# A delta-rule recurrence: half of its working tile moves into PSUM, and the leaf scatters go first

## The chip, the cores and the metric

One core of a Trainium2 chip. Five engines run side by side and meet at semaphores: TensorE (PE), VectorE (DVE), ScalarE (ACT), GpSimd (POOL) and SyncE (SP), which issues DMAs. SBUF tiles have 128 partitions. PSUM has eight banks of 128 x 512 fp32; TensorE writes only there, GpSimd can't reach it. The metric is the device time of one execution in microseconds. Everything is fp32.

## The reference

```python
x = x + kda(layernorm(x)) + moe(layernorm(x))        # x: 2048 tokens x 256
# kda, 16 heads, 128 channels each, state St 128 x 128 per head:
def step(St, inp):
    kt, qt, vt, at, bt = inp
    Sk = einsum('bhij,bhj->bhi', St, kt)
    err = Sk - vt
    Sn = at[..., None] * St - (bt[..., None] * err)[..., None] * kt[:, :, None, :]
    ot = einsum('bhij,bhj->bhi', Sn, qt)
    return (Sn, ot)
# moe: 16 experts, 4 per token, hidden 448: silu(x Wg) * (x Wu) Wd, weighted sum
```
k, q, v come from projections with a causal convolution of 4 taps and Silu; the output is layer-normed per head, gated and projected.

## The kernel before

Four phases: the norm, the projections (spilled to DRAM), the recurrence with the experts, and the output. All of the change lies in `recurrence_phase`, which runs from about 697 to 3412 us of the span (first and last `leafm` product).

The recurrence goes through 64 chunks of 32 tokens. In a chunk, `z` (128 channels x 16 heads x 32 tokens) holds the errors that k meets, and `zq` the same sums for q. `z_init` fills both from TensorE's sums over the old state (`bank_z`, two banks) times running decays `prec`, and subtracts v from `z`. Then the triangular system within the chunk is solved:
- Four leaves of 8 tokens. `leaf(i)` on VectorE goes through 7 tokens; at each it multiplies the later rows' coefficients `leafm` with the token's `z` (`tmp<-leafm,z`) and adds the product to the later tokens (`z<-z,tmp`). Each of the 14 instructions waits for the one before by `link`. Widths fall from 16 x 7 = 112 elements to 16.
- Between the leaves three levels: VectorE scales `z` into `uc`, TensorE turns it (`level_turn`), ScalarE copies the turned tile to SBUF (`turned`), TensorE multiplies with `gram` (`level_sum`), VectorE adds (`level_k`, and `level_q` for `zq`).
- At the end `uc` of all 32 tokens is turned into `utc`; with it and the new chunk's cross products `z_cross` completes the sums for the next `z_init`.

The sums over pairs and fours of tokens (`smalls`) are needed by q only and run one chunk late: GpSimd's `finish` makes `us` from `z`, TensorE turns (`small_turn`) and sums (`small_sum`), VectorE adds. `finish` also makes `wk` = `z` x `kqd`. The state gets `utc` x `kn` added (`state_sum`, `state_add`), is scaled on ScalarE (`scale_state`, four parts) and turned for the next chunk (`state_turn`, `turned_state`, four parts of four heads). `prepare` on GpSimd makes the decays and spans of the next chunk. `experts(q, b, c, slot)` puts a piece of expert work into four slots of each chunk on each engine. In the first 8 chunks there is none.

`grams_of` on SyncE's queue takes the products of k with k and q, which must become matrices of blocks on a diagonal, through DRAM: written once (`gram_dram`), scattered by 16 DMAs into other DRAM tensors, some in single elements, then loaded as `leafm`, `gram`, `kqd` and `grams`. `leaf_matrix` multiplies `leafm` with the decays at the end of the chunk before its own.

The order on each engine is written out by hand in its `chunk`, and no engine overtakes within its queue. The banks: `bank_z` two, `bank_t` turned tiles, `bank_c` level sums, `bank_p` small and k products, `bank_up` two state turns and the fours, `bank_gate` and `bank_y` the experts. `z` and `zq` are two SBUF buffers each, by the chunk's parity.

## Time and profile before

| | |
|---|---|
| time before, median of 3 runs | 3719.63 us (3681.04 to 3721.76) |
| the profiled execution's own time | 3688.82 us |
| its span, first to last instruction | 3686.9 us |
| granted TensorE clock over the span | 0.863 |
| PE, DVE, ACT, POOL busy | 2907.7, 2925.5, 1565.4, 1921.9 us |

The rows of durations, here and below, are of that one profiled execution. "Busy" of an engine leaves out its waits. In a row of a group the number behind x is how many instructions, then their busy time, the mean of one in ns, and the engine's idle time just before them with what ended it.

### The profile page before, as it was taken

How to read it: one execution, taken by the hardware profiler on the slowest of the kernel's cores; microseconds unless marked ns; L12 is line 12 of the kernel's file. 1: busy time of each engine (PE TensorE's matmuls, PEld its weight loads, DVE VectorE, ACT ScalarE, POOL GpSimd, SP SyncE). 2: the span in 40 equal slices, each digit the busy share in tenths (PEclk: the TensorE clock that was granted, in tenths of full speed). 3: DMA queues.
4: the chain of work that ended last, by engine and by line, in shares of the span. 5: the costliest groups of instructions: out<-in, count | busy, mean ns of one | idle time of the engine just before them, and what ended most of it. 6: DMA issues, size and time to landing. Idle time of an engine off the chain costs nothing. (4 is left out here: it accounts for less than half of the span.)

```text
span 3686.9 us, 65550 instructions
## 1 busy us (share of the span) xinstructions
PE 2907.7 (79%) x17728; PEld 2290.9 (62%) x17728; DVE 2925.5 (79%) x7427; ACT 1565.4 (42%) x3670; POOL 1921.9 (52%) x2792
## 2 busy tenths in 40 slices
PE   6999998466677777787778777777777787777799
PEld 3888887344456666566566566656556665666466
DVE  3888887788888888787888788878788887888455
ACT  3666665233333333333334333333333333333465
POOL 1555555577756655555655446545454555555222
PEclk8999999677788888888888889888888878888899
DMA  8454454544455555555555555555555555555654
GB/s 320 147 171 147 138 171 146 150 115 119 126 182 155 158 142 141 156 169 154 155 145 147 162 153 148 143 155 141 141 146 153 176 149 156 141 145 170 213 191 137
DMA packets 545233, 578.23 MB, mean 157 GB/s; under 512 B 253440, under 2 KB 461568, under 8 KB 524288
## 3 DMA queue, kind: packets, MB, share of 16 engines
q1 hardware_dynamic: 472944, 307.07, 27.7%
q0 software_dynamic: 18528, 140.79, 13.3%
q10 hardware_dynamic: 53424, 126.51, 11.2%
q8 instruction: 135, 2.21, 0.3%
q14 instruction: 202, 1.65, 0.2%
HBM read 421.63 MB, written 156.84 MB: 157 GB/s over the span
## 5 line engine op out<-in xcount | busy, mean ns | idle before, releaser
L1372 DVE TENSOR_TENSOR z<-z,tmp 128x112 f32<-128x112 f32 (+8 forms) x1984 | 634.2, 320 | 71.8 <-DVE tmp L1369 3.5
L1369 DVE TENSOR_TENSOR tmp<-leafm,z 128x112 f32<-128x112 f32 (+6 forms) x1792 | 550.0, 307 | 79.2 <-issue 18.1
L414 DVE SCALAR_TENSOR_TENSOR st<-bank,cw,st 128x256 f32<-128x256 f32 x1152 | 463.0, 476 | 95.1 <-ACT st L380 95.1
L908 POOL TENSOR_TENSOR us<-z,suf 128x256 f32<-128x256 f32 x64 | 48.3, 754 | 702.2 <-DVE uc L1369 702.1
L1014 PE MATMUL bank<-cst,uc 128*128 128x128 f32 x512 | 125.4, 336 | 322.7 <-DVE uc L1369 322.7
L971 PEld LDWEIGHTS bank<-xn,wblk 128*112 128x112 f32 x2688 | 360.0, 198 | 29.7 <-issue 16.9
L345 PE MATMUL bank<-xn,w 128*128 x1536 | 358.8, 383 | 23.3 <-DVEq L400 23.3
L1061 PE MATMUL bank<-kn,utc 128*128 128x512 f32 x512 | 324.6, 769 | 51.9 <-DVE z L1428 51.8
L971 PE MATMUL bank<-xn,wblk 128*112 128x128 f32 x2688 | 359.6, 292 | 0.0
L821 POOL TENSOR_TENSOR decay<-decay,inb 128x64 f32<-128x64 f32 (+5 forms) x390 | 299.5, 768 | 115.2 <-DVE leafm L1369 89.6
L435 POOL TENSOR_TENSOR st<-st,sg 128x768 f32<-128x768 f32 x129 | 233.2, 1808 | 240.4 <-ACT sg L369 240.4
L345 PEld LDWEIGHTS bank<-xn,w 128*128 128x128 f32 x1536 | 291.9, 190 | 68.6 <-issue 23.4
L1256 ACT ACTIVATE state<-state,tot 128x128 f32<-128x128 f32 x1024 | 312.8, 388 | 43.3 <-DVE state L1372 22.4
L1044 PEld LDWEIGHTS bank<-inb,stateT 128*128 128x128 f32 x2080 | 312.3, 238 | 27.1 <-issue 21.6
L1044 PE MATMUL bank<-inb,stateT 128*128 128x64 f32 x2080 | 307.6, 320 | 21.4 <-issue 21.4
L1026 PE MATMUL bank<-gram,uts 128*128 128x256 f32 x512 | 202.9, 508 | 130.5 <-ACT uts L1190 127.3
L1014 PEld LDWEIGHTS bank<-cst,uc 128*128 128x128 f32 x512 | 71.4, 168 | 359.7 <-DVE uc L1369 359.5
L1220 ACT ACTIVATE xn<-bank 112x256 f32<-112x256 f32 x168 | 64.4, 384 | 488.2 <-PE bank L971 487.5
L1051 PE MATMUL bank<-cross,utc 128*128 128x256 f32 x520 | 234.4, 628 | 43.2 <-ACT utc L1190 43.2
L380 ACT ACTIVATE st<-bank,chs,cw 128x256 f32<-128x256 f32 x384 | 188.7, 560 | 181.7 <-PE bank L345 181.7
L803 POOL TENSOR_TENSOR kb<-inb,nb 128x512 f32<-128x512 f32 x66 | 84.6, 1282 | 312.5 <-PE bank L985 304.5
L352 PE MATMUL bank<-xn,w 128*128 x1024 | 241.9, 378 | 0.0
(175 smaller groups left out, 6053.1 us busy)
## 6 DMA issues: line engine op xcount, KB each, us to landing
spill<-st SPq DMA_DIRECT2D x136, 640.0 KB, 7.1
inb<-spill ACTq DMA_DIRECT2D x66, 1024.0 KB, 5.0
leafm<-leaf_dram SPq DMA_DIRECT2D x65, 896.0 KB
gram<-g_dram SPq DMA_DIRECT2D x130, 256.0 KB, 7.8
grams<-gq_dram SPq DMA_DIRECT2D x65, 384.0 KB
nb<-betas ACTq DMA_DIRECT2D x66, 256.0 KB, 5.5
ospill<-ob ACTq DMA_DIRECT2D x66, 256.0 KB, 2.4
kqd<-kqd_dram SPq DMA_DIRECT2D x65, 256.0 KB
```

Source lines behind the costliest of these rows:

```text
L345: mm = pe.matmul(taps_ps[h % 2][i], w3[i][:, k, cols], xn3[:, k, bass.ds(b * BLK, HALO + BLK)], start=(k == 0), stop=(k == KT - 1))
L352: mm = pe.matmul(gates_ps[h % 2][:, i - A_], w3[i][:, k, cols], xn3[:, k, bass.ds(b * BLK + HALO, BLK)], start=(k == 0), stop=(k == KT - 1))
L414: ins = dve.scalar_tensor_tensor(out=acc, in0=taps_ps[h % 2][i][:, tap:tap + BLK].rearrange("p (c t) -> p c t", c=CPP), scalar=cw[:, w0:w0 ...
L435: pool.tensor_tensor(kqv, kqv, sg3[h % 2], ALU.mult).then_inc(silu_done.sem, 1)
L821: ins = pool.tensor_tensor(column(decay, j)[:, :, 1:], column(decay, j + 1), al[:, :, j + 1:j + 2].broadcast_to([P, NM, n]), ALU.mult)
L971: mm = pe.matmul(bank[0:FP, (2 * x + f) * P:(2 * x + f + 1) * P], wbuf[i][:, lo:lo + FP], xgT[:, k * P:(k + 1) * P], start=(k == 0), stop= ...
L1044: pe.matmul(bank_z[h // 8][:, (h % 8) * 64:(h % 8 + 1) * 64].rearrange("p (x t) -> p x t", x=2), stT[:, h * D:(h + 1) * D], kq3(c)[:, :, h ...
L1051: mm = pe.matmul(bank_z[g // 2][:, (g % 2) * 256:(g % 2 + 1) * 256], utc[:, g * P:(g + 1) * P], cross[:, g * 256:(g + 1) * 256], start=Fal ...
L1061: pe.matmul(bank_z[g % 2][:], utc[:, g * P:(g + 1) * P], kn[:, g * 512:(g + 1) * 512], start=True, stop=True).then_inc(s_mm.sem, 1)
L1256: ins = act.activation(own, own, ACT.Identity, scale=tot[c][:, h:h + 1])
L1369: return dve.tensor_tensor(o, x, y, ALU.mult)
L1372: return dve.tensor_tensor(o, x, y, ALU.add)
```

## The change

The part of z for k lives in a PSUM bank. `bank_up` is renamed `bank_k` and holds, through the chunk, what the SBUF tile `z[c]` held: `z_init` writes there, leaves, levels and `uc` read and write there. When the last leaf is done ScalarE copies the bank once into `z[c]` (`z_copy`) for GpSimd's `finish` and for the small turns of the next chunk; `z_init` waits for that copy (`zs_cp`) and no longer for `wk`. `zq` stays in SBUF.

The bank's former users move: all four state turns use the two banks `bank_z`, behind the scaling of parts 2 and 3, and the fours use `bank_p` after the pairs have been read, so `small_turn`, `small_sum` and `smalls` are cut in two, the second half (`fours_turn`, `turned_fours`, `fours`) standing at the chunk's end.

On SyncE's queue the single-element leaf scatter goes right behind the other leaf scatters, the one count of all scatters becomes three (`leaf_spread`, `gram_spread`, `gq_spread`), and each load waits for its own.

```diff
-    bank_gate, bank_up, bank_y = ps[5], ps[6], ps[7]
+    bank_gate, bank_k, bank_y = ps[5], ps[6], ps[7]
...
                     n = LEAF - 1 - j
                     sp.dma_start(flat(leaf_dram, COL[j], (n, NM), (1, n)),
                                  flat(gram_dram, j * ROW + j + 1, (LEAF * (ROW + 1), NM), (1, n))
-                                 ).then_inc(scattered.sem, 16)
-                for o in range(2):
-                    for x in range(2):
-                        diagonal(g8_dram, (2 * o + x) * P, o * 16 * (ROW + 1), 8, x, 4 * P, HROW, H)
-                for x in range(2):
-                    diagonal(g16_dram, x * 2 * GP, 0, 16, x, 2 * P, HROW, H)
-                for i, k in ((2, 4), (1, 2)):
-                    diagonal(gq_dram, i * 2 * GP, 0, k, 1, 2 * P, 2 * k * (ROW + 1), H * CH // (2 * k))
+                                 ).then_inc(leaf_spread.sem, 16)
                 with nc.allow_non_contiguous_dma(reason="single elements of a diagonal"):
                     sp.dma_start(flat(leaf_dram, COL[LEAF - 2], (1, NM), (1, 1)),
                                  flat(gram_dram, (LEAF - 2) * (ROW + 1) + 1, (LEAF * (ROW + 1), NM), (1, 1))
-                                 ).then_inc(scattered.sem, 16)
+                                 ).then_inc(leaf_spread.sem, 16)
+                for o in range(2):
+                    for x in range(2):
+                        diagonal(g8_dram, (2 * o + x) * P, o * 16 * (ROW + 1), 8, x, 4 * P, HROW, H, gram_spread)
+                for x in range(2):
+                    diagonal(g16_dram, x * 2 * GP, 0, 16, x, 2 * P, HROW, H, gram_spread)
+                sp.wait_ge(leaf_spread.sem, leaf_spread.at(r, 16 * LEAF_PARTS))
+                if m is not None:
+                    sp.wait_ge(u_ready.sem, u_ready.at(m, 0))
+                sp.dma_start(leafm[c][:], flat(leaf_dram, 0, (0, P), (1, LM))).then_inc(leaf_in[c], 32)
+                for i, k in ((2, 4), (1, 2)):
+                    diagonal(gq_dram, i * 2 * GP, 0, k, 1, 2 * P, 2 * k * (ROW + 1), H * CH // (2 * k), gq_spread)
+                with nc.allow_non_contiguous_dma(reason="single elements of a diagonal"):
                     sp.dma_start(flat(gq_dram, 0, (2 * P + 1, HT // 2), (1, 1)),
                                  flat(gram_dram, CH + 1, (2 * (ROW + 1), HT // 2), (1, 1))
-                                 ).then_inc(scattered.sem, 16)
+                                 ).then_inc(gq_spread.sem, 16)
                     sp.dma_start(flat(kqd_dram, 0, (1, HT), (1, 1)),
-                                 flat(gram_dram, CH, (ROW + 1, HT), (1, 1))).then_inc(scattered.sem, 16)
-                sp.wait_ge(scattered.sem, scattered.at(r, 16 * SCATTERS))
+                                 flat(gram_dram, CH, (ROW + 1, HT), (1, 1))).then_inc(gq_spread.sem, 16)
+                sp.wait_ge(gram_spread.sem, gram_spread.at(r, 16 * GRAM_PARTS))
                 if m is not None:
-                    sp.wait_ge(u_ready.sem, u_ready.at(m, 0))
                     sp.wait_ge(c_mm.sem, c_mm.at(m, 0))
-                    sp.wait_ge(wk_ready.sem, wk_ready.at(m, 0))
-                sp.dma_start(leafm[c][:], flat(leaf_dram, 0, (0, P), (1, LM))).then_inc(leaf_in[c], 32)
                 sp.dma_start(gram[c][:, 0:4 * P], flat(g8_dram, 0, (4 * P, P), (1, 4 * P))).then_inc(gram_in[c], 16)
                 sp.dma_start(gram[c][:, 4 * P:8 * P].rearrange("p (q n) -> p q n", q=4),
                              flat(g16_dram, 0, (2 * P, P), (GP, 4), (1, P))).then_inc(gram_in[c], 16)
+                sp.wait_ge(gq_spread.sem, gq_spread.at(r, 16 * GQ_PARTS))
+                if m is not None:
+                    sp.wait_ge(wk_ready.sem, wk_ready.at(m, 0))
                 sp.dma_start(kqd[c][:], flat(kqd_dram, 0, (0, P), (1, HT))).then_inc(kqd_in[c], 32)
                 if m is not None:
                     sp.wait_ge(cs_mm.sem, cs_mm.at(m, 2))
                              flat(gq_dram, 0, (2 * P, P), (GP, 6), (1, P))).then_inc(gq_in[c], 32)
...
 
                 pool.wait_ge(uts_mm.sem, uts_mm.at(m, 2))
-                pool.wait_ge(u_ready.sem, u_ready.at(m, 4))
+                pool.wait_ge(zs_cp.sem, zs_cp.at(m, 1))
                 pool.tensor_tensor(blocks(us[:, 0:256], 2), halves(z[c][:], 2, 0), blocks(suf[2][c][:], 2), ALU.mult)
...
             def state_turn(m, g):
 
-                pe.wait_ge(st_scaled.sem, st_scaled.at(m, g + 1))
-                if g == 0:
-                    pe.wait_ge(cs_used.sem, cs_used.at(m, 0))
-                elif g == 1:
-                    pe.wait_ge(st_cp.sem, st_cp.at(m, 1))
+                if g < 2:
+                    pe.wait_ge(st_scaled.sem, st_scaled.at(m, g + 3))
                 else:
-                    pe.wait_ge(s_ready.sem, s_ready.at(m, 4))
-                bank = bank_up if g < 2 else bank_z[g - 2]
+                    pe.wait_ge(st_cp.sem, st_cp.at(m, g - 1))
+                bank = bank_z[g % 2]
                 for x in range(4):
                     mm = pe.transpose(bank[:, x * P:(x + 1) * P], st[:, (4 * g + x) * D:(4 * g + x + 1) * D], ident)
                 mm.then_inc(st_mm.sem, 1)
...
+            def fours_turn(r):
+
+                pe.wait_ge(cs_used.sem, cs_used.at(r, 1))
                 for g in range(2):
...
-            def small_sum(r, c, turns):
-
-                pe.wait_ge(gq_in[c], turns)
-                for part, bank in ((0, bank_p), (1, bank_up)):
-                    pe.wait_ge(uts_cp.sem, uts_cp.at(r, part + 1))
-                    for g in range(4 * part, 4 + 2 * part):
-                        mm = pe.matmul(bank[:, (g % 4) * P:(g % 4 + 1) * P], uts[:, g * P:(g + 1) * P],
-                                       grams[c][:, g * P:(g + 1) * P], start=True, stop=True)
-                    mm.then_inc(cs_mm.sem, 1)
+            def small_sum(r, c, part):
+
+                pe.wait_ge(uts_cp.sem, uts_cp.at(r, part + 1))
+                for g in range(4 * part, 4 + 2 * part):
+                    mm = pe.matmul(bank_p[:, (g % 4) * P:(g % 4 + 1) * P], uts[:, g * P:(g + 1) * P],
+                                   grams[c][:, g * P:(g + 1) * P], start=True, stop=True)
+                mm.then_inc(cs_mm.sem, 1)
...
-                    state_turn(m, 0)
 
                     level_turn(m, 2, u16, 2)
                     level_sum(m, 2, c, 2, 2)
+                    small_turn(m, rc, kn_cp.at(m, 4))
+                    experts(q, b, c, 2)
+                    state_turn(m, 0)
                     state_turn(m, 1)
-                    small_turn(m, rc, kn_cp.at(m, 4), st_cp.at(m, 2))
-                    experts(q, b, c, 2)
                     if b or c or q is not None:
-                        small_sum(m, rc, (n if c == 0 else n + 1) * 32)
+                        pe.wait_ge(gq_in[rc], (n if c == 0 else n + 1) * 32)
                     else:
-                        small_sum(m, 0, 32)
+                        pe.wait_ge(gq_in[0], 32)
+                    small_sum(m, rc if b or c or q is not None else 0, 0)
                     state_turn(m, 2)
                     state_turn(m, 3)
 
                     level_turn(m, 3, u8[1], 1)
                     level_sum(m, 3, c, 1, 1)
+                    fours_turn(m)
                     z_state(r, rc)
+                    small_sum(m, rc if b or c or q is not None else 0, 1)
                     level_turn(m, 4, uc, 4)
...
-                copy(stT[:, g * 512:(g + 1) * 512], (bank_up if g < 2 else bank_z[g - 2])[:]).then_inc(st_cp.sem, 1)
+                copy(stT[:, g * 512:(g + 1) * 512], bank_z[g % 2][:]).then_inc(st_cp.sem, 1)
...
+            def z_copy(m, c):
+
+                act.wait_ge(wk_ready.sem, wk_ready.at(m, -1))
+                act.wait_ge(u_ready.sem, u_ready.at(m, 4))
+                copy(z[c][:], bank_k[:]).then_inc(zs_cp.sem, 1)
...
-                turned_state(m, 0)
                 turned(m, 2, 2 * P)
-                turned_state(m, 1)
                 turned_small(m)
-                experts(q, b, c, 2)
                 scale_state(m, c, 2)
                 scale_state(m, c, 3)
+                turned_state(m, 0)
+                turned_state(m, 1)
+                experts(q, b, c, 2)
                 turned_state(m, 2)
                 turned_state(m, 3)
                 turned(m, 3, P)
+                turned_fours(m)
+                z_copy(m, c)
...
-            def smalls(zq, pre2, pre4, r):
+            def smalls(zq, pre2, r):
 
                 dve.wait_ge(cs_mm.sem, cs_mm.at(r, 1))
                 add(halves(zq, 1, 1), halves(zq, 1, 1), blocks(bank_p[:, 0:256], 1)).then_inc(q_step.sem, 1)
                 mul(blocks(tmps[:, 0:256], 2), blocks(bank_p[:, 256:512], 2), blocks(pre2, 2)).then_inc(cs_used.sem, 1)
-                dve.wait_ge(cs_mm.sem, cs_mm.at(r, 2))
-                mul(blocks(tmps[:, 256:512], 4), blocks(bank_up[:, 0:256], 4), blocks(pre4, 4)).then_inc(cs_used.sem, 1)
                 dve.wait_ge(q_step.sem, q_step.at(r, 1))
                 dve.wait_ge(cs_used.sem, cs_used.at(r, 1))
                 add(halves(zq, 2, 1), halves(zq, 2, 1), blocks(tmps[:, 0:256], 2)).then_inc(q_step.sem, 1)
+
+            def fours(zq, pre4, r):
+
+                dve.wait_ge(cs_mm.sem, cs_mm.at(r, 2))
+                mul(blocks(tmps[:, 256:512], 4), blocks(bank_p[:, 0:256], 4), blocks(pre4, 4)).then_inc(cs_used.sem, 1)
+                dve.wait_ge(q_step.sem, q_step.at(r, 2))
                 dve.wait_ge(cs_used.sem, cs_used.at(r, 2))
-                dve.wait_ge(q_step.sem, q_step.at(r, 2))
                 add(halves(zq, 4, 1), halves(zq, 4, 1), blocks(tmps[:, 256:512], 4)).then_inc(q_step.sem, 1)
 
...
-                dve.wait_ge(wk_ready.sem, wk_ready.at(r, -1))
+                dve.wait_ge(zs_cp.sem, zs_cp.at(r, 0))
                 v3, p3 = heads(inb[c][:, 2 * HT:3 * HT]), heads(prec[:])
-                z3, zq3 = heads(z[c][:]), heads(zq[c][:])
+                z3, zq3 = heads(bank_k[:]), heads(zq[c][:])
...
-                smalls(zq[rc][:], pre[2][last][:], pre[4][last][:], m)
+                smalls(zq[rc][:], pre[2][last][:], m)
                 level_k(3, 8, 24)
                 leaf(3)
-                mul(uc[:], z[c][:], sufc[c][:]).then_inc(u_ready.sem, 1)
+                mul(uc[:], bank_k[:], sufc[c][:]).then_inc(u_ready.sem, 1)
                 level_q(3, 8, 24)
+                fours(zq[rc][:], pre[4][last][:], m)
```

Three places, as the order of instructions shows them. First TensorE's queue in the middle of an odd chunk of the loop, from level 2 on; the bank's number is that of its output (0 and 1 are `bank_z`, 4 `bank_p`, 5 `bank_gate`, 6 `bank_up` or `bank_k`). Before:

```order
L1026 MATMUL bank3<-gram1,uts 128x256 x2
L1075 MATMUL bank6<-cst,state 128x128 x4
L1083 MATMUL bank4<-cst,z0 128x128 x2
L1086 MATMUL bank4<-cst,us 128x128 x2
L1090 MATMUL bank6<-cst,us 128x128 x2
...
L971 MATMUL bank5<-xn,wblk 112x128 x8
...
L1099 MATMUL bank4<-grams0,uts 128x128 x4
L1099 MATMUL bank6<-grams0,uts 128x128 x2
...
L1075 MATMUL bank0<-cst,state 128x128 x4
L1075 MATMUL bank1<-cst,state 128x128 x4
L1014 MATMUL bank2<-cst,uc 128x128
...
L1026 MATMUL bank3<-gram1,uts 128x256
```

Now:

```order
L1035 MATMUL bank3<-gram1,uts 128x256 x2
L1089 MATMUL bank4<-cst,z0 128x128 x2
L1092 MATMUL bank4<-cst,us 128x128 x2
...
L980 MATMUL bank5<-xn,wblk 112x128 x8
...
L1081 MATMUL bank0<-cst,state 128x128 x4
L1081 MATMUL bank1<-cst,state 128x128 x4
...
L1106 MATMUL bank4<-grams0,uts 128x128 x4
L1081 MATMUL bank0<-cst,state 128x128 x4
L1081 MATMUL bank1<-cst,state 128x128 x4
L1023 MATMUL bank2<-cst,uc 128x128
...
L1035 MATMUL bank3<-gram1,uts 128x256
L1099 MATMUL bank4<-cst,us 128x128 x2
```

The state turns (L1075, now L1081) left bank 6 and stand in a row of four around the pairs' sum; the fours' turn (L1090, now L1099) went behind level 3.

Second, ScalarE's queue in the same chunk, before:

```order
L1190 COPY stateT<-bank 128x512 [waits st_mm]
...
L1190 COPY uts<-bank 128x512 [waits uts_mm]
L1190 COPY uts<-bank 128x256 [waits uts_mm]
...
L1220 ACTIVATE xn<-bank 112x256 [waits y_mm,gu_mm]
...
L1256 ACTIVATE state<-state,tot 128x128 [waits s_ready]
L1256 ACTIVATE state<-state,tot 128x128 x3
...
L1256 ACTIVATE state<-state,tot 128x128 [waits s_ready]
L1256 ACTIVATE state<-state,tot 128x128 x3
L1190 COPY stateT<-bank 128x512 [waits st_mm] x2
L1190 COPY uts<-bank 128x128 [waits ut_mm]
L1190 COPY utc<-bank 128x512 [waits ut_mm]
```

Now:

```order
L1203 COPY uts<-bank 128x512 [waits uts_mm]
...
L1269 ACTIVATE state<-state,tot 128x128 [waits s_ready]
L1269 ACTIVATE state<-state,tot 128x128 x3
...
L1269 ACTIVATE state<-state,tot 128x128 [waits s_ready]
L1269 ACTIVATE state<-state,tot 128x128 x3
L1203 COPY stateT<-bank 128x512 [waits st_mm] x2
...
L1233 ACTIVATE xn<-bank 112x256 [waits y_mm,gu_mm]
L1203 COPY stateT<-bank 128x512 [waits st_mm] x2
L1203 COPY uts<-bank 128x128 [waits ut_mm]
L1203 COPY uts<-bank 128x256 [waits uts_mm]
L1203 COPY z<-bank 128x512 [waits u_ready,wk_ready]
L1203 COPY utc<-bank 128x512 [waits ut_mm]
```

No state copy stands between the level's copy and the smalls' any more; the scaling comes ahead of the first state copy and of the expert's activation, and `z<-bank` stands ahead of `utc<-bank`.

Third, SyncE's queue, from the sixth leaf scatter on, before:

```order
L729 DMA leaf_dram<-gram_dram 64x2
L710 DMA g_dram<-gram_dram 16x8x8 x4
L710 DMA g_dram<-gram_dram 16x16x16 x2
L710 DMA gq_dram<-gram_dram 64x4x4
L710 DMA gq_dram<-gram_dram 128x2x2
L740 DMA leaf_dram<-gram_dram 64x1
L743 DMA gq_dram<-gram_dram 256x1
L746 DMA kqd_dram<-gram_dram 512x1
L753 DMA leafm<-leaf_dram 128x1792 [waits scattered]
```

Now:

```order
L732 DMA leaf_dram<-gram_dram 64x2
L736 DMA leaf_dram<-gram_dram 64x1
L713 DMA g_dram<-gram_dram 16x8x8 x4
L713 DMA g_dram<-gram_dram 16x16x16 x2
L747 DMA leafm<-leaf_dram 128x1792 [waits u_ready,leaf_spread]
L713 DMA gq_dram<-gram_dram 64x4x4
L713 DMA gq_dram<-gram_dram 128x2x2
L751 DMA gq_dram<-gram_dram 256x1
L754 DMA kqd_dram<-gram_dram 512x1
L759 DMA gram<-g_dram 128x512 [waits c_mm,gram_spread]
```

The leaf load moved from behind all scatters to ahead of the last four.

## Rows read from the trace of the kernel before

**Rows 1.** The page: busy time of each engine, share of the span, instructions.
```profile
PE 2907.7 (79%) x17728; PEld 2290.9 (62%) x17728; DVE 2925.5 (79%) x7427; ACT 1565.4 (42%) x3670; POOL 1921.9 (52%) x2792
```
**Rows 2.** The page, costliest groups: count, busy us, mean ns, idle before.
```profile
L1372 DVE TENSOR_TENSOR z<-z,tmp 128x112 f32<-128x112 f32 (+8 forms) x1984 | 634.2, 320 | 71.8 <-DVE tmp L1369 3.5
L1369 DVE TENSOR_TENSOR tmp<-leafm,z 128x112 f32<-128x112 f32 (+6 forms) x1792 | 550.0, 307 | 79.2 <-issue 18.1
```
**Rows 3.** The groups by form, VectorE, whole span.
```profile
L1369 DVE TENSOR_TENSOR leafm<-leafm,decay 128x1792 f32<-128x1792 f32 x65 | 159.3, 2451 | 78.6 <-DMA leafm<-leaf_dram 78.6
L1428 DVE TENSOR_TENSOR z<-z,inb 128x256 f32<-128x256 f32 x130 | 69.2, 533 | 0.0
L1369 DVE TENSOR_TENSOR z<-bank,prec 128x256 f32<-128x256 f32 x130 | 53.6, 413 | 4.6 <-PE bank L1051 4.6
L1369 DVE TENSOR_TENSOR tmp<-bank,pre 128x128 f32<-128x128 f32 x128 | 37.2, 290 | 92.4 <-PE bank L1026 88.9
```
**Rows 4.** Timeline, VectorE, one chunk: leaf 0, first instruction and the one behind it.
```profile
2004.72 0.43 DVE L1369 TENSOR_TENSOR tmp<-leafm,z 128x112 f32<-128x112 f32 x1
...
2010.54 0.41 DVE L1369 TENSOR_TENSOR uc<-z,suf 128x128 f32<-128x128 f32 x1
```
**Rows 5.** The same for leaf 3: first, last, and the one behind it.
```profile
2031.25 0.27 DVE L1369 TENSOR_TENSOR tmp<-leafm,z 128x112 f32<-128x112 f32 x1
...
2034.69 0.18 DVE L1372 TENSOR_TENSOR z<-z,tmp 128x16 f32<-128x16 f32 x1
2034.90 0.69 DVE L1369 TENSOR_TENSOR uc<-z,sufc 128x512 f32<-128x512 f32 x1
```
**Rows 6.** Timeline, GpSimd beside leaf 0.
```profile
2008.27 0.74 POOL L846 TENSOR_TENSOR prec<-prec,runa 128x256 f32<-128x256 f32 x1
```
**Rows 7.** Timeline, VectorE: starts of levels 1, 2 and 3 in that chunk.
```profile
2012.82 0.29 DVE L1369 TENSOR_TENSOR tmp<-bank,pre 128x128 f32<-128x128 f32 x1 [0.34 <-PE bank L1026]
...
2022.23 0.42 DVE L1369 TENSOR_TENSOR tmp<-bank,pre 128x256 f32<-128x256 f32 x1 [0.48 <-PE bank L1026]
...
2030.60 0.29 DVE L1369 TENSOR_TENSOR tmp<-bank,pre 128x128 f32<-128x128 f32 x1 [0.52 <-PE bank L1026]
```
**Rows 8.** ScalarE: timeline of that chunk; then a group by form.
```profile
2008.91 0.39 ACT L1220 ACTIVATE xn<-bank 112x256 f32<-112x256 f32 x1 [1.28 <-PE bank L971]
...
2025.81 2.43 ACT L1256 ACTIVATE state<-state,tot 128x128 f32<-128x128 f32 x8
...
2036.41 0.58 ACT L1190 COPY utc<-bank 128x512 f32<-128x512 f32 x1 [6.67 <-PE bank L1014]
...
L1190 ACT COPY a_cur<-inb 128x512 f32<-128x512 f32 x64 | 39.6, 619 | 6.9 <-DVE ob L1372 5.1 <-issue 0.4
```
**Rows 9.** Timeline, TensorE, that chunk.
```profile
2016.47 1.89 PE L985 MATMUL bank<-wblk,xn 112*128 112x256 f32 x8
...
2021.07 1.13 PE L1026 MATMUL bank<-gram,uts 128*128 128x256 f32 x4 [0.54 <-ACT uts L1190]
...
2025.33 1.50 PE L1099 MATMUL bank<-grams,uts 128*128 128x128 f32 x12
...
2030.40 3.68 PE L1044 MATMUL bank<-inb,stateT 128*128 128x64 f32 x32
...
2037.05 3.78 PE L1051 MATMUL bank<-cross,utc 128*128 128x256 f32 x8 [0.68 <-ACT utc L1190]
```
**Rows 10.** Timeline, SyncE's queue, that chunk: start, issue time of the group.
```profile
2008.58 3.65 SPq L729 DMA_DIRECT2D leaf_dram<-gram_dram  x6
2012.28 3.83 SPq L710 DMA_DIRECT2D g_dram<-gram_dram  x6
...
2029.42 0.37 SPq L753 DMA_DIRECT2D leafm<-leaf_dram  x1
```
**Rows 11.** Timeline, VectorE, the end of the chunk.
```profile
2037.27 2.99 DVE L1369 TENSOR_TENSOR leafm<-leafm,decay 128x1792 f32<-128x1792 f32 x1 [0.70 <-DMA leafm<-leaf_dram]
...
2041.72 0.41 DVE L1369 TENSOR_TENSOR z<-bank,prec 128x256 f32<-128x256 f32 x1
```

41 lines of the change are left out of this document (25 added, 16 removed).

## The prediction

> **What bounds the kernel now.** I read the page's busy line first [rows 1]: VectorE and TensorE are both busy 79% of the span, ScalarE 42%, GpSimd 52%. A share over all phases doesn't say who sets the pace, so the next view is the costliest groups [rows 2]. Two VectorE groups, the leaf product `tmp<-leafm,z` (1792 = 64 chunks x 28) and its addition `z<-z,tmp` (1984 = 64 x 31), take 1184 us, mean 307 and 320 ns. They are a chain: each waits for the one before. The third view is the timeline of one chunk, where the reader should compare two runs of the same 14 instructions. In leaf 3 they take 0.27 us at 112 elements, 0.18 at 16, and go from 2031.25 to 2034.90, 3.65 us [rows 5]. In leaf 0 they go from 2004.72 to 2010.54, 5.82 us [rows 4]. Beside leaf 0 GpSimd works through its spans [rows 6]; beside leaf 3 it waits. So the long ones are VectorE and GpSimd hindering each other.
>
> Who is not hindered: instructions that read one operand from PSUM. `z<-bank,prec` takes 413 ns in the mean over 130, although GpSimd works beside it in nearly every chunk, while `z<-z,inb` of the same size beside it takes 533 [rows 3]. That is the row on which the change stands or falls.
>
> Second, VectorE waits 78.6 us in all for `leafm<-leaf_dram` [rows 3]. The queue shows why: leaf scatters are issued from 2008.58, and the leaf load only at 2029.42, when all the scatters, the slow single elements too, have landed [rows 10].
>
> **Part 1: z's k half in PSUM.** Clean lengths from leaf 3 [rows 5]: (0.27+0.18)/2 = 0.225 us in the mean. Of the 31 additions a chunk 28 are of this kind, two have 128 elements and one 256; at the slope (0.27-0.18)/96 = 0.94 ns per element they are 0.285 and 0.405, and the mean is 0.235. Removed, if PSUM operands end the hindrance: 1792 x (307-225) = 147 us and 1984 x (320-235) = 169 us [rows 2]; 128 x (533-413) = 15 us for the subtraction [rows 3]. Together 331 us, 5.2 us a chunk.
>
> Added: reads and writes of PSUM. Per chunk 28 products and the 4 that make `uc` only read it; 28 + 3 additions, 2 products and 2 subtractions of the start write it: 35 writes. Reading: `tmp<-bank,pre` at 128 elements takes 290 ns, the clean slope gives 285; `z<-bank,prec` at 256 takes 413, the slope 405 [rows 3, 5]. I take 0. Writing PSUM from VectorE stands nowhere in this trace. Lower bound: it may be quicker; ScalarE's 512-wide copy takes 619 ns from SBUF and 0.58 us from PSUM [rows 8], and 40 ns x 35 is 1.4 us a chunk gained. Upper bound: either half of an instruction's fixed 0.165 us (0.18 less 16 x 0.94 ns) once more, 0.08 x 35 = 2.9 us, or, as source and target are one bank, half the rate on some 2816 elements (1792 in the leaves, 512 in the levels, 512 in the start), 0.94 ns x 2816 = 2.6 us. I take 0, as the reads, the nearest rows, cost nothing; both ends go into the range.
>
> The Trainium skill speaks against this: "VectorE: DVE Perf Modes", section "The TRN2 errata — SBUF-src ops pay a fixed extra latency per instruction", has for VectorE a fixed 58 cycles from SBUF and 120 from PSUM. By that figure each of some 65 reading instructions would cost 65 ns more, 4.2 us a chunk as an estimate, and the gain would be all but gone. The reads of this trace disagree with it.
>
> ScalarE's copy `z<-bank` is a 512-wide copy, 0.58 us by its like [rows 8]. It can start when `uc<-z,sufc` is done (2035.59) and ends some 0.7 us later; TensorE turns `uc` beside it, and ScalarE took up the turned `uc` at 2036.41, 0.8 us later [rows 5, 8]. Hidden; uncovered it is at most 0.58 x 64 = 37 us. GpSimd's `us` and `wk` start 0.6 us later; TensorE and VectorE want them half a chunk and nearly a chunk later: nothing.
>
> **Part 2: leaf scatters and load first.** Scatters cost the queue 3.65/6 = 0.61 us each; the single-element leaf scatter moves ahead of eight others, the leaf load ahead of the four that end the list. Ahead of the load stand seven leaf scatters and six diagonals, 2008.58 + 3.65 + 0.61 + 3.83 = 2016.7, and the leaf scatters' landing: near 2018 instead of 2029.4 [rows 10]. It is needed at 2034 to 2037: even with the 7.8 us from its issue to the start of `leafm` that it took here [rows 10, 11] it is there. The wait of 78.6 us (1.23 a chunk) goes. The other scatters start a few us later, and the load `grams` now waits for the fours' sum at the chunk's end; both are wanted in the next chunk: nothing.
>
> **Part 3: turns and sums reordered.** No instruction is added on TensorE. What counts is who is late once VectorE is faster, so I walk through the shown chunk:
> - Leaf 0 would be done at 2004.72 + 3.65 = 2008.4, but the expert product waits for ScalarE's Silu, which ends at 2009.3 [rows 8]. With it and two state additions level 1 starts near 2011.1 instead of 2012.82 [rows 7]: 1.7 gained.
> - Leaf 1 then ends at 15.5 (2015.5), `u16` 0.4 later, `zq` and state additions at 18.1. TensorE's state sums and expert work (2016.47 to 2018.36) move up by the 1.7. ScalarE's kn copies and two expert copies, which took until 2019.5, end 1.7 sooner, at 17.8; the state copy of 0.58 that stood ahead of the level's is gone, so the level's sum of 1.13 ends at 19.4 [rows 9]. Level 2 at 19.4 against 22.23: 2.8 gained, and VectorE now waits 1.3 for it.
> - Leaf 2 to 25.0. Behind level 2 TensorE turns the smalls (some 0.9, to 20.3), ScalarE copies them (0.6, 20.9), scales the state for 2.43 (23.3), before it stood at 25.81 behind the Silu [rows 8]. TensorE does expert work to 22.2, then its queue stands at the state turn for the scaling: turns at 22.3 and 23.4, smalls' sum to 25.0 (VectorE just arrives), turns 2 and 3 to 26.3, ScalarE's copies to 26.9, level 3's turn, copy and sum to 28.0. Level 3 at 28.0 against 30.60: 2.6 gained, VectorE waits 1.3.
> - Leaf 3 and `uc` to 32.9, `zq` 0.6, fours 0.86: `leafm` starts at 34.3 against 37.27 [rows 11]: 3.0 gained. `z_cross` ends 5.2 after `uc` [rows 5, 9], 38.2; VectorE comes at 34.3 + 4.45 = 38.7, as it took from 2037.27 to 2041.72 [rows 11]. Just hidden. `z_state` (3.68) with the fours' turn and a third of the sums' 1.50, some 4.6, fits beside leaf 3, its `uc` and level product, 5.0 [rows 9].
>
> Sum: 3.0, plus 0.24 for two subtractions, plus 1.23 - 0.70 = 0.53 since this chunk waited only 0.70 for `leafm` [rows 11]: 3.77 us a chunk, x 64 = 241 us. Of 331 + 79 on VectorE some 170 go into the new waits. The profiled execution took 3688.8 (span 3686.9, 1.9 around it): 3448. The median of the shown runs is 3719.6, 31 higher, the lowest 3681.0; I add half, 16: **3465 us**.
>
> **Rivals.**
> (a) A PSUM write has its price, 2.6 to 2.9 us a chunk. Of it some 1 us falls into the new waits, so with none or all of that hidden 0.9 to 2.2 us a chunk stay of the gain, counted from 3705 (3688.8 + 16): 3565 to 3645. For it: no row shows such a write, and target and source share a bank. Against: free reads.
> (b) The chain over ScalarE and TensorE (scaling, four turns over two banks, level 3) is later than my walk has it; TensorE's queue stands at a state turn with the smalls' sum behind it. If level 3 gains 1 instead of 2.6, half the gain is left: 3585. For it: before, two state turns lay ahead of the scaling; now all four follow. Against: the scaling starts over 2 us sooner.
> (c) Reads cost too, in a way that the present reads, of TensorE's results, don't show: the bank was written by VectorE itself an instruction earlier. At (3.77 + 1)/65 = 73 ns on each of 65 reading instructions nothing is left, 3705; from about 59 ns on the change is within 2%. The rows of reads [rows 3] speak against it. The cycle table of the Trainium skill's page would land here.
> (d) Slower: an in-place instruction in one bank can't overlap reading and writing and takes twice as long. 35 x 0.235 = 8.2 us a chunk, less 2.6 of waits it fills, less 3.8: +1.8 a chunk, 3820. It decides from (3.8+2.6)/35 = 0.18 us per write. Against: nothing direct, but an instruction reading PSUM streams at 0.94 ns per element like any other.
> (e) The change doesn't do what it says for the leaf load: it still lands late, behind expert weights. Then 1.23 is not gained: 3540; it lies in my range.
>
> **Numbers.** Forecast 0.61 with (e) in it, own range 3385 to 3545; (a) 0.17; (b) 0.12; (c) 0.05; (d) 0.05. The range goes from 3385, 5 us a chunk (3.77 and most of the lower bound of the writes), to 3610, which takes in over half of (a) and nearly all of (b); under 0.2 is left out. A measurement of this kernel tells about 2%, 74 us, from no change (its runs differ by 1.1%): faster by over 2% is below 3645: forecast, (a), (b): 0.88; within 2% (c) and a rest: 0.07; slower 0.05.
>
> **What the profile after would show.** Right: the leaf product and the addition, now `bank<-bank,tmp`, at 225 to 240 ns each; leaf 0 as long as leaf 3; no wait for `leafm`; more waits of `tmp<-bank,pre` for TensorE, some 2.5 us a chunk, where the two narrow levels now have 88.9 us in all [rows 3]. (a) shows as an addition of 300 ns or more while products stay at 225, the same beside a busy and an idle GpSimd; a longer 112-element addition alone says half rate. (b) shows as clean lengths with over 4 us of waits a chunk. (c) shows in the products too. What would make it wrong beyond these: GpSimd still hindering an instruction with one PSUM operand when that instruction also reads `leafm` from SBUF.

## The result, and the profile after

| | before | after | ratio, 95% interval |
|---|---|---|---|
| median, 4 runs each | 3714.8 us (3681.0 to 3721.8) | 3412.4 us (3398.7 to 3440.6) | 0.921 (0.913 to 0.930) |
| the same kernels again, on another chip, 7 and 4 runs | 3688.7 us | 3366.2 us (3362.6 to 3378.3) | 0.912 (0.908 to 0.916) |
| profiled execution (span) | 3688.8 us (3686.9) | 3440.6 us (3438.7) | |
| profiled execution, second profile of after | | 3368.1 us (3366.2) | |

The forecast was 3465 us with a range of 3385 to 3610: the time lies in the range, 53 us under the forecast. From profile to profile 248 us went, where 241 were forecast. That nearness is partly luck, as the second profile shows: there 321 went. Both profiles of after are therefore read below.

The busy line and the two leaf groups of the page after, which answer to [rows 1] and [rows 2]:

```profile
PE 2713.1 (79%) x17728; PEld 2134.1 (62%) x17728; DVE 2593.2 (75%) x7427; ACT 1597.2 (46%) x3734; POOL 1893.5 (55%) x2792
...
L1397 DVE TENSOR_TENSOR bank<-bank,tmp 128x112 f32<-128x112 f32 (+8 forms) x1984 | 482.7, 243 | 71.5 <-DVE tmp L1394 3.0
...
L1394 DVE TENSOR_TENSOR tmp<-leafm,bank 128x112 f32<-128x112 f32 (+6 forms) x1792 | 398.1, 222 | 84.4 <-issue 23.4
```

The mean product fell from 307 to 222 ns, the mean addition from 320 to 243. VectorE has as many instructions as before and is busy 332 us less (2925.5 - 2593.2). TensorE has as many matmuls as before too, yet it is busy 195 us less. Nothing in the change explains that at once, and the prediction had nothing of it.

Groups by form of after, second profile, VectorE. They answer to [rows 3]:

```profile
L1394 DVE TENSOR_TENSOR leafm<-leafm,decay 128x1792 f32<-128x1792 f32 x65 | 161.6, 2485 | 13.4 <-DMA leafm<-leaf_dram 13.4
L1397 DVE TENSOR_TENSOR zq<-zq,xn 128x256 f32<-128x256 f32 x130 | 83.7, 644 | 13.5
L1397 DVE TENSOR_TENSOR bank<-bank,tmp 128x112 f32<-128x112 f32 x256 | 72.2, 282 | 8.8
L1394 DVE TENSOR_TENSOR tmp<-leafm,bank 128x112 f32<-128x112 f32 x256 | 68.8, 269 | 26.1 <-issue 18.4 <-DVE bank L1456 0.3
...
L1456 DVE TENSOR_TENSOR bank<-bank,inb 128x256 f32<-128x256 f32 x130 | 54.4, 419 | 0.0
...
L1397 DVE TENSOR_TENSOR bank<-bank,tmp 128x16 f32<-128x16 f32 x256 | 46.6, 182 | 8.9
L1394 DVE TENSOR_TENSOR tmp<-leafm,bank 128x16 f32<-128x16 f32 x256 | 46.2, 181 | 8.8
L1394 DVE TENSOR_TENSOR tmp<-bank,pre 128x128 f32<-128x128 f32 x128 | 36.9, 288 | 78.3 <-PE bank L1035 74.6 <-issue 2.0
```

The subtraction that took 533 ns takes 419. Products keep the clean lengths of [rows 5] (0.27 at 112 elements, 0.18 at 16); the additions, which now write the bank, are 282 at 112 and 182 at 16. The addition `zq<-zq,xn` still has all its operands in SBUF. It runs twice a chunk, took 420 ns in the mean before, and now takes 644: moved in time, its second part falls beside GpSimd, which in the chunk shown below starts `us<-z,suf` at 1899.99 while this addition runs from 1900.13 for 0.88 us.

VectorE's waits (us in total, times, longest), before, then after, first profile, and then those of the second:

```profile
DVE tmp L1369 <- PE bank L1026: 139.7, 140, 3.1
...
DVE xn L1369 <- ACT xn L1220: 32.8, 36, 2.4
```
```profile
DVE tmp L1394 <- PE bank L1035: 127.2, 106, 6.8
DVE xn L1394 <- ACT xn L1233: 111.2, 50, 5.2
...
DVE leafm L1394 <- DMA leafm<-leaf_dram: 64.4, 18, 11.3
```
```profile
DVE tmp L1394 <- PE bank L1035: 115.9, 107, 3.2
...
DVE xn L1394 <- ACT xn L1233: 91.0, 46, 6.1
```

The rows of `tmp` are the waits for the level sums (all three levels), those of `xn` the waits for the Silu; for `leafm` the kernel before had 78.6 [rows 3]. So the wait for `leafm` is 64.4 us in one execution of the same kernel and 13.4 in another. The DMA queue shows the difference. First profile of after, then the second, waits of the queue from 1100 to 3100 us of the span:

```profile
SPq L765 <- DMA kqd_dram<-gram_dram: 447.5, 52, 24.2
SPq L721 <- ACT gs L1203: 168.0, 35, 8.9
...
SPq L727 <- DMA grams<-gq_dram: 94.5, 36, 5.9
```
```profile
SPq L765 <- DMA kqd_dram<-gram_dram: 427.6, 53, 15.4
SPq L721 <- ACT gs L1203: 326.1, 50, 9.4
...
SPq L727 <- DMA grams<-gq_dram: 20.6, 11, 4.2
```

The wait for `gs` is the queue being early: it stands ready before a chunk's data is there. In the first profile it is early 35 times in 52 chunks, in the second in nearly every chunk. In the first it waited up to 24.2 us for the single-element scatters to land, and 94.5 us in all, against 20.6, for the `grams` load that the next chunk's leaf scatters stand behind.

**The shown chunk.** The same chunk (the 32nd) in the second profile of after, VectorE, timeline. It answers to [rows 4, 5, 7, 11]:

```profile
1872.39 0.26 DVE L1394 TENSOR_TENSOR tmp<-leafm,bank 128x112 f32<-128x112 f32 x1
...
1876.03 0.29 DVE L1394 TENSOR_TENSOR uc<-bank,suf 128x128 f32<-128x128 f32 x1
...
1877.98 0.29 DVE L1394 TENSOR_TENSOR tmp<-bank,pre 128x128 f32<-128x128 f32 x1
...
1886.21 0.42 DVE L1394 TENSOR_TENSOR tmp<-bank,pre 128x256 f32<-128x256 f32 x1 [1.76 <-PE bank L1035]
...
1894.16 0.29 DVE L1394 TENSOR_TENSOR tmp<-bank,pre 128x128 f32<-128x128 f32 x1 [0.76 <-PE bank L1035]
...
1900.93 2.54 DVE L1394 TENSOR_TENSOR leafm<-leafm,decay 128x1792 f32<-128x1792 f32 x1
```

Leaf 0 goes from 1872.39 to 1876.03, 3.64 us, as long as leaf 3 before. Counted from the start of leaf 0, levels 1, 2 and 3 and `leafm` started at 8.10, 17.51, 25.88 and 32.55 us; now at 5.59, 13.82, 21.77 and 28.54. Gained: 2.5, 3.7, 4.1 and 4.0, where the walk had 1.7, 2.8, 2.6 and 3.0. The walk was too pessimistic at each step: by 0.8 us at level 1 already, as its wait for the Silu didn't come, and by 0.9, 1.5 and 1.0 behind it. The waits at levels 2 and 3 are there, 1.76 + 0.76 = 2.52 us against the walk's 2.6, but the sums they wait for come earlier than it had them.

**TensorE's clock.** One window over most of the chunk loop, before, then the second profile of after (columns: window, its us; busy us of PE, PEld, DVE, ACT, POOL; granted clock, DMA share, GB/s):

```profile
690.00:3090.00 2400.00, 1814.48 (x12453) 1427.93 (x12454) 2003.39 (x5211) 880.92 (x2312) 1348.24 (x2149) 0.83 0.53 149
```
```profile
690.00:3090.00 2400.00, 1855.30 (x14176) 1470.53 (x14177) 1958.30 (x5931) 1037.56 (x2703) 1509.21 (x2418) 0.91 0.67 169
```

In the same time TensorE did 14176 matmuls instead of 12453 and idled less, 545 us against 586. Its granted clock rose from 0.83 to 0.91 of 2.4 GHz; a share under 1 is time spent at 1.2 GHz. One group by form, before and then the second profile of after:

```profile
L1051 PE MATMUL bank<-cross,utc 128*128 128x256 f32 x520 | 234.4, 628 | 43.2 <-ACT utc L1190 43.2
```
```profile
L1060 PE MATMUL bank<-cross,utc 128*128 128x256 f32 x520 | 160.2, 462 | 43.2 <-ACT utc L1203 43.2
```

The same 520 matmuls of `z_cross` are busy 74 us less. That shows the clock and not time gained: VectorE waits for `z_cross` only 4.6 us in all before [rows 3] and 7.6 after. In the shown chunk the clock can be followed at a place that VectorE does wait behind. TensorE's timeline, level 1's turn and the second four state sums, and the clock while they ran; before, and then the second profile of after:

```profile
2011.01 0.33 PE L1014 MATMUL bank<-cst,uc 128*128 128x128 f32 x1 [2.38 <-DVE uc L1369]
...
2012.57 3.41 PE L1061 MATMUL bank<-kn,utc 128*128 128x512 f32 x4
```
```profile
2013.50:2014.50 1.00, 1.00 (x3) 0.48 (x2) 0.97 (x2) 0.92 (x4) 1.00 (x2) 0.50 0.11 6
```
```profile
1876.38 0.33 PE L1023 MATMUL bank<-cst,uc 128*128 128x128 f32 x1 [0.74 <-DVE uc L1394]
...
1877.78 1.88 PE L1070 MATMUL bank<-kn,utc 128*128 128x512 f32 x4
...
1884.56 1.61 PE L1035 MATMUL bank<-gram,uts 128*128 128x256 f32 x4 [1.34 <-ACT uts L1203]
```
```profile
1877.70:1879.60 1.90, 1.90 (x7) 0.87 (x6) 1.59 (x7) 1.90 (x8) 1.74 (x5) 1.00 0.57 175
```

Before, TensorE had idled 2.38 us for a held-up leaf 0, and behind it ran four sums at 0.50, which is 1.2 GHz. After, leaf 0 is done sooner, TensorE has idled 0.74 us, and the same four run at 1.00, 2.4 GHz: 1.5 us less. The kn copies and the level 2 sum stand behind them. The level 2 sum itself then gives some of it back: it takes 1.61 us with the clock at 0.65, where it took 1.13 before [rows 9].

### The profile page after: what moved, and what is told of

Its sections match the earlier page's. It is cut to its first block and busy times, and to the rows that moved or that the text cites. A ratio compares the mean times of both kernels' runs of the same rounds, so it can differ in the third digit from the quotient of the medians.

```text
span 3438.7 us, 65489 instructions
## 1 busy us (share of the span) xinstructions
PE 2713.1 (79%) x17728; PEld 2134.1 (62%) x17728; DVE 2593.2 (75%) x7427; ACT 1597.2 (46%) x3734; POOL 1893.5 (55%) x2792
## 5 line engine op out<-in xcount | busy, mean ns | idle before, releaser
L1397 DVE TENSOR_TENSOR bank<-bank,tmp 128x112 f32<-128x112 f32 (+8 forms) x1984 | 482.7, 243 | 71.5 <-DVE tmp L1394 3.0
L1394 DVE TENSOR_TENSOR tmp<-leafm,bank 128x112 f32<-128x112 f32 (+6 forms) x1792 | 398.1, 222 | 84.4 <-issue 23.4
L830 POOL TENSOR_TENSOR decay<-decay,inb 128x64 f32<-128x64 f32 (+5 forms) x390 | 286.6, 735 | 92.0 <-DVE leafm L1394 62.2
L1035 PE MATMUL bank<-gram,uts 128*128 128x256 f32 x512 | 182.8, 465 | 169.8 <-ACT uts L1203 156.9
L1070 PEld LDWEIGHTS bank<-kn,utc 128*128 128x128 f32 x512 | 106.9, 227 | 284.1 <-DVE bank L1456 164.3
L1053 PE MATMUL bank<-inb,stateT 128*128 128x64 f32 x2080 | 249.3, 280 | 21.6 <-issue 21.6
L1053 PEld LDWEIGHTS bank<-inb,stateT 128*128 128x128 f32 x2080 | 247.2, 198 | 21.8 <-issue 21.8
L1203 ACT COPY uts<-bank 128x128 f32<-128x128 f32 (+2 forms) x322 | 120.9, 376 | 294.2 <-PE bank L1092 140.8
L1035 PEld LDWEIGHTS bank<-gram,uts 128*128 128x128 f32 x512 | 90.8, 208 | 220.3 <-issue 176.6
L1023 PE MATMUL bank<-cst,uc 128*128 128x128 f32 x512 | 108.5, 294 | 132.9 <-DVE uc L1394 130.3
```

The lines of the kernel that those rows point to most:

```text
L830: ins = pool.tensor_tensor(column(decay, j)[:, :, 1:], column(decay, j + 1), al[:, :, j + 1:j + 2].broadcast_to([P, NM, n]), ALU.mult)
L1035: mm = pe.matmul(bank_c[:, g * 256:(g + 1) * 256].rearrange("p (x n) -> p x n", x=2), ut[:, g * P:(g + 1) * P], block, start=True, stop=True)
L1053: pe.matmul(bank_z[h // 8][:, (h % 8) * 64:(h % 8 + 1) * 64].rearrange("p (x t) -> p x t", x=2), stT[:, h * D:(h + 1) * D], kq3(c)[:, :, h ...
L1070: pe.matmul(bank_z[g % 2][:], utc[:, g * P:(g + 1) * P], kn[:, g * 512:(g + 1) * 512], start=True, stop=True).then_inc(s_mm.sem, 1)
L1394: return dve.tensor_tensor(o, x, y, ALU.mult)
L1397: return dve.tensor_tensor(o, x, y, ALU.add)
```

## The experiments

Each ratio is against the kernel before on the same chip, with its 95% interval. The kernels of different experiments mostly ran on different chips, where the kernel before took from 3689 to 3715 us, so up to a per cent between two of them may be the chips'.

**1. z's k half back in SBUF, the rest of the change kept.**
```
-                pool.wait_ge(zs_cp.sem, zs_cp.at(m, 1))
+                pool.wait_ge(u_ready.sem, u_ready.at(m, 4))
...
-                z_copy(m, c)
...
-                z3, zq3 = heads(bank_k[:]), heads(zq[c][:])
+                z3, zq3 = heads(z[c][:]), heads(zq[c][:])
```


> The changed kernel with only the place of k's part of z put back: the z of the chunk lives in SBUF, GpSimd and VectorE both read it there, ScalarE copies nothing. The state turns, the fours' own group and the new order of the DMA queue stay. Theory 1 (the time came from VectorE no longer being held up by GpSimd's reads): leaf 0's products and additions lengthen again, leaf 0 takes 6 us or more a chunk against 3.7, VectorE's busy time rises by 280 to 340 us, and the time goes from 3412 to 3640 to 3740 us, the place of z being nearly the whole change. Rival (the time came from the shared banks, the later state turns and the queue, and the shorter instructions only moved idle time): the busy time rises as well, but the time stays at 3400 to 3520 us.

Measured: 3611.9 us, ratio 0.977 (0.973 to 0.981). The busy time is back, as theory 1 has it; the time lies 28 us under its band. Page of this kernel:
```profile
PE 2820.5 (78%) x17728; PEld 2216.8 (61%) x17728; DVE 2912.9 (81%) x7427; ACT 1563.8 (43%) x3670; POOL 1886.3 (52%) x2792
...
L1396 DVE TENSOR_TENSOR z<-z,tmp 128x112 f32<-128x112 f32 (+8 forms) x1984 | 643.9, 325 | 70.9 <-DVE tmp L1393 2.6
```
The place of z is worth 200 us against the first measurement of after (3412) and 246 against the second (3366). What I had left out of the band is the next experiment.

**2. The queue's new order alone, in the kernel before** (the scatters, counts and loads of the diff's SyncE part).

> The kernel before with only the new order of the DMA queue and its three counts. The prediction gave this part 1.2 us a chunk, all of the wait for leafm of 78.6 us: then 3630 to 3645 us against 3715, the wait for leafm near 0. Rival (the wait stays, since the scatters of one chunk still stand behind the loads of the chunk before): within 20 us of the kernel before, the wait for leafm at 50 to 90 us.

Measured: 3624.1 us, ratio 0.982 (0.979 to 0.985). 73 us, and the wait is gone:
```profile
L1377 DVE TENSOR_TENSOR leafm<-leafm,decay 128x1792 f32<-128x1792 f32 x65 | 164.8, 2535 | 0.0
```
Part 2 of the prediction was right in its own setting. Experiment 1, which holds this order and the reordered turns and sums, is only 12 us under it, with intervals that overlap: the shared banks and the fours' own group gain nothing clear of the runs' spread while z is in SBUF.

**3. The change with the old order of the queue.**

> The changed kernel with only the DMA queue's order put back: all scatters in the old order behind one count, then leafm, gram, kqd and grams. Theory 1 (the place of z is everything, the queue nothing): 3400 to 3450 us, with VectorE's wait for leafm between 60 and 90 us in all. Theory 2 (the queue's new order is a good part of what was gained beyond the forecast of 241 us): 3470 to 3550 us, the wait for leafm over 120 us. Theory 3 (the new order costs, because the grams load now holds the queue to the end of the chunk): 3330 to 3395 us, the wait for leafm under 30 us.

Measured: 3399.2 us, ratio 0.919 (0.916 to 0.923), VectorE's wait for `leafm` 58.4 us. The time is 1 us and the wait 2 us under theory 1's bands. Against the second measurement of after (0.912, 0.908 to 0.916) the new order is worth 26 us by the ratios and 33 by the medians, well under what it gives alone, and the intervals touch; against the first it would be worth nothing. Experiment 10 settles it.

**4. Each group of scatters waits only for the load that reads its own DRAM tensor.**
```
                     sp.wait_ge(leaf_in[1 - c], turns * 32)
-                    sp.wait_ge(gram_in[1 - c], turns * 32)
-                    sp.wait_ge(gq_in[1 - c], turns * 32)
-                    sp.wait_ge(kqd_in[1 - c], turns * 32)
```
The `gram_in` wait now stands behind the leaf scatters, the other two behind the `leafm` load.

> The changed kernel, in which each group of scatters waits only for the load that reads its own DRAM tensor: the leaf scatters for the leafm load two chunks' turns back, no longer for the grams load issued last. Theory (the 64 us of waiting for leafm that are left come from the queue: the leaf scatters stand behind the grams load, which now goes out at the end of a chunk): the wait for leafm falls under 30 us and the time to 3340 to 3390 us. Rival (the queue itself is late, its wait for the landing of the single-element scatters and for the fours' sum stands ahead of the leaf scatters whatever they wait for): wait for leafm 50 us or more, time within 20 us of 3412.

Measured: 3378.6 us, ratio 0.916 (0.912 to 0.920), no wait for `leafm` at all. The numbers are the theory's, but experiment 9 takes the proof away: the unedited kernel did as well.

**5. The first expert product behind two state additions.**
```
-                experts(0)
                 state_add(0)
                 state_add(1)
+                experts(0)
```


> The changed kernel, in which VectorE's first expert product stands behind the first two additions into the state instead of ahead of them, with the DMA queue as the change left it. Theory (in the changed kernel VectorE reaches this product 3 us earlier in the chunk than before and so waits for ScalarE's Silu, 111 us in all against 33): the additions fill that wait, VectorE's wait for xn falls under 50 us and the time to 3350 to 3390 us from 3412. Rival (the state additions were needed early by GpSimd or TensorE, or the time is given back at level 1 and at the wait for leafm, which grows past 90 us): within 20 us of 3412.

Measured: 3370.6 us, ratio 0.913 (0.907 to 0.920). Wait and time lie in the theory's bands, which were counted from 3412, but against the second measurement of after (3366.2) nothing is gained. Waits of this kernel:
```profile
DVE tmp L1394 <- PE bank L1035: 143.2, 159, 3.5
...
DVE xn L1394 <- ACT xn L1233: 48.8, 44, 3.2
```
Of the 42 us that the Silu wait lost (91.0 - 48.8), 27 came back at the level sums (143.2 - 115.9). The rival had this part: time is given back at the level sums. Its other signs didn't come: the wait for `leafm` is 12.5 us and not over 90, and the time is 42 us from 3412 and not within 20.

**6. Edits 4 and 5 together.**

> Both of the edits that aim at the two waits left in the changed kernel: each group of scatters waits only for the load of its own DRAM tensor, and the first expert product stands behind the state additions. Each group waiting for its own load gave 3379 us. Theory (with the leafm load early, what VectorE gains at the Silu wait isn't given back): 3310 to 3350 us, both waits together under 60 us. Rival (TensorE's and ScalarE's chain through the chunk then ends last, levels 1 to 3 wait for what the product used to wait for): 3360 to 3385 us, with VectorE's wait for the level sums over 160 us against 121.

Measured: 3356.3 us, ratio 0.909 (0.905 to 0.913), the best of all, but its interval meets that of the unedited kernel's second measurement. Waits: 38.6 us for the Silu, 3.7 for `leafm`, 146.5 for the level sums. The gain over the unedited kernel is some 10 us and not clear of noise, so the rival is nearer, although both its numbers (3360 us, 160 us of level waits) were a little too high.

**7 and 8. Work on GpSimd that nothing needs, beside leaf 3.** Both kernels get, ahead of `finish`:
```
+                pool.wait_ge(c_mm.sem, c_mm.at(m, 3))
+                for i in range(6):
+                    pool.wait_ge(extra.sem, extra.at(m, i))
+                    pool.tensor_tensor(dense[:, 0:128], dense[:, 128:256], dense[:, 128:256],
+                                       ALU.mult).then_inc(extra.sem, 1)
```
The kernel before with it:

> The kernel before with extra work on GpSimd that computes nothing needed: beside leaf 3, where GpSimd is idle, six multiplications of 128 columns with both operands in SBUF, some 400 ns each by the 128x256 ones at 790. Theory 1 (VectorE's operations with both operands in SBUF are held up while GpSimd reads SBUF): leaf 3 grows from 3.7 us to between 4.6 and 6.5 us a chunk, and its single products and additions show two lengths. Rival (leaf 0 was long for another cause, such as the multiplication with k's weights on the same columns of z, or DMA traffic at the start of a chunk): leaf 3 stays at 3.7 us.

The changed kernel with it:

> The changed kernel with the same six idle multiplications on GpSimd beside leaf 3. Theory 1 (an operation of VectorE with one operand in PSUM and one in SBUF is not held up): leaf 3 stays within 0.1 us of 3.66 us a chunk, and the time within 30 us of 3412. Rival (PSUM operands only lessen it, because the other operand still comes from SBUF): leaf 3 grows by 0.4 us or more.

Measured: one execution each, 3765.3 us (the kernel before on that chip: 3694.3) and 3374.7 us, 37 us under 3412 and so 7 outside theory 1's band, but 9 from the second measurement of after. The timeline of one leaf 3, before with the extra work, GpSimd's row first and then VectorE's:
```profile
2082.82 2.79 POOL L906 TENSOR_TENSOR dense<-dense 128x128 f32<-128x128 f32 x6 [9.83 <-PE bank L1032]
```
```profile
2083.40 0.43 DVE L1376 TENSOR_TENSOR tmp<-leafm,z 128x112 f32<-128x112 f32 x1
2083.86 0.44 DVE L1379 TENSOR_TENSOR z<-z,tmp 128x112 f32<-128x112 f32 x1
2084.34 0.43 DVE L1376 TENSOR_TENSOR tmp<-leafm,z 128x96 f32<-128x96 f32 x1
...
2085.28 0.43 DVE L1376 TENSOR_TENSOR tmp<-leafm,z 128x80 f32<-128x80 f32 x1
2085.74 0.24 DVE L1379 TENSOR_TENSOR z<-z,tmp 128x80 f32<-128x80 f32 x1
```
GpSimd ends at 2085.61. Until then each of VectorE's instructions takes 0.43 or 0.44 us whatever its size and starts 0.46 to 0.48 us behind the one before, the pace of GpSimd's six (2.79 / 6 = 0.465 us each); the next one, at 2085.74, is clean. The same stretch of the changed kernel with the extra work:
```profile
1887.28 2.79 POOL L915 TENSOR_TENSOR dense<-dense 128x128 f32<-128x128 f32 x6 [7.43 <-PE bank L1041]
```
```profile
1887.80 0.27 DVE L1401 TENSOR_TENSOR tmp<-leafm,bank 128x112 f32<-128x112 f32 x1
1888.11 0.28 DVE L1404 TENSOR_TENSOR bank<-bank,tmp 128x112 f32<-128x112 f32 x1
```
Nothing is lengthened. This is the mechanism of part 1, shown by switching it on where it wasn't. Over the chunks from 1100 to 3100 us, from leaf 3's first product to the start of `uc<-z,sufc`, leaf 3 grew from 3.68 to 4.54 us in the mean, a little under the expected band; in the changed kernel it stayed at 3.66. The Trainium skill's page "SBUF — State Buffer", section "Who interferes with whom", has it so: a VectorE instruction with two SBUF inputs contends with a GpSimd one that reads SBUF, one with at most one SBUF input, outside the modes that take both of VectorE's port pairs, doesn't. These traces agree, 0.43 against 0.27 us at 112 elements.

**9. The changed kernel, unedited, once more.**

> The changed kernel once more, unedited, since the profiled execution of it was the longest of its four (3440.6 against 3398.7 to 3423.0 us) and two near relatives of it with the same DMA queue waited for leafm only 12 and 15 us in all. If the 64 us of that wait belong to the kernel, a second profile shows 50 us or more again, and the time is 3400 to 3430. If they come from transfers that happened to land late in one execution, it shows 10 to 35 us, the DMA queue's own wait for ScalarE's gs rises from 168 to 250 us or more between 1100 and 3100 us of the span, and the profiled time is 3360 to 3410 us.

Measured: 3366.2 us, ratio 0.912 (0.908 to 0.916), `leafm` waits 13.4 us, the queue's wait for `gs` 326 us. The second reading holds: most of the 64 us were late landings in the profiled execution. They don't explain the whole distance of the two measurements: all four executions of the first (from 3398.7 us) took longer than all four of this one (to 3378.3), and the kernel before took 26 us longer there too.

**10. The old order of the queue with the product moved.**

> The changed kernel with the old order of the DMA queue and the first expert product behind the two state additions. It asks whether the queue's order matters once VectorE's wait for Silu is gone. With the new order this product's move gave 3371 us, with each group waiting for its own load as well 3356. If the old order holds the leafm load to the last scatter and chunks are now shorter, VectorE waits for leafm 60 to 110 us and the time is 3375 to 3400 us. If the two orders are worth the same in the changed kernel, 3355 to 3375 us with a wait under 40 us.

Measured: 3403.0 us, ratio 0.923 (0.919 to 0.927), wait for `leafm` 75.4 us against 12.5 with the new order (experiment 5). On the same chip as experiment 9 this is 1% slower, 37 us, with intervals apart, although the product's move cost nothing in experiment 5. The time is 3 us over the first band and speaks for it: the new order does gain in the changed kernel too, with experiment 3 some 25 to 35 us.

**11 and 12. Idle transposes on TensorE.**
```
                 if i > 1:
                     pe.wait_ge(ut_cp.sem, ut_cp.at(m, i - 1))
+                for _ in range(4):
+                    pe.transpose(bank_t[:, 0:P], ident, ident)
+                pe.wait_ge(u_ready.sem, u_ready.at(m, i))
```


> The kernel before with four idle 128x128 transposes on TensorE ahead of each wait for a turned level (256 places), into the bank that the turn itself overwrites; at these places TensorE waits 323 us in all for VectorE, 1.26 us each, and four transposes take some 0.6 us by the 0.60 of a state turn. It asks for the part of the changed kernel's gain that my walk didn't hold: TensorE's granted clock, 0.863 in the mean before, 0.909 and 0.917 in the two profiles of after, at the same number of matmuls. Theory (the clock rises because TensorE idles less, and a quicker TensorE then shortens the chain): the clock comes out at 0.89 or more, the real matmuls are quicker, and the time falls by 20 to 80 us although work was added. Rival (the clock follows something else, or TensorE's speed isn't on VectorE's path): the clock stays within 0.01 of 0.863 and the time within 20 us, or rises by up to 40 us as some of the transposes delay a turn.

Measured: 3670.0 us (6 runs), ratio 0.990 (0.986 to 0.993): 40 us faster with 1024 matmuls added. The mean granted clock is 0.900 against 0.863. The same row as above, group by form of this kernel, and its window:
```profile
L1052 PE MATMUL bank<-cross,utc 128*128 128x256 f32 x520 | 189.8, 528 | 43.2 <-ACT utc L1191 43.2
```
```profile
690.00:3090.00 2400.00, 1823.39 (x13478) 1440.93 (x13478) 2041.69 (x5277) 897.72 (x2345) 1367.23 (x2157) 0.88 0.52 150
```
So in this kernel the clock rises when TensorE's waits are filled, and the time falls. That a faster TensorE shortened the chain is not shown by that. Of VectorE's waits the level sums' fell by only 8 us (131.7), the Silu's by 18 (14.5) and `leafm`'s by 21 (57.7), and its busy time rose by 19 (2944.8): the profiled spans differ by 24.5 us, and nearly as much lies in the wait for a DMA.

> The same idle transposes in the changed kernel with its two waits treated (each group of scatters waits for its own load, the first product behind the state additions), which took 3356 us. There TensorE's clock is 0.917 and its waits for VectorE are shorter than before. Theory: the clock is at 0.94 or more and the time 3320 to 3350 us, as level sums are what VectorE still waits for. Rival: the waits are too short for the transposes, turns come later, and the time is 3360 to 3400 us.

Measured: 3466.3 us, ratio 0.935 (0.931 to 0.939), 110 us slower than without the transposes. The clock is 0.921 against 0.917, no more than two executions of one kernel differ, and VectorE's wait for level sums is 154.5 us against 146.5: the transposes gained nothing. The loss lies in the wait for `leafm`, 3.7 us in experiment 6:
```profile
DVE leafm L1397 <- DMA leafm<-leaf_dram: 123.8, 26, 12.4
```
From 1100 to 3100 us the DMA queue was early for `gs` in only 24 of its chunks against 53 in experiment 6. The rival's direction is right, but the cost is two and a half times the upper end of what it had (44 us). Why the scatters land later there wasn't found.

## Why the prediction was right, and where not

- **What bounds it:** right. VectorE's leaf instructions with both operands in SBUF were held up by GpSimd. Experiments 7 and 8 show it from both sides, and experiment 1 gives it its size.
- **Part 1, the gain of 331 us:** VectorE's busy time fell by 332. Its parts were products 152 (forecast 147), additions 151.5 (169), the subtraction 15 (15). That the sum agrees to 1 us is luck: the narrower `uc` products (17 us) and the levels' additions to `zq` (27), which I hadn't counted, gained too, and `zq<-zq,xn` lost some 30.
- **The price of a PSUM write, taken as 0:** it is about 10 ns. At 112 elements the addition takes 282 ns and the product, of the same sources but with an SBUF target, 269; at 16 elements 182 and 181, and at 128 the addition 299 and the product `uc<-bank,suf` 291. Before, products and additions in SBUF were of one length where GpSimd was idle (0.27 at 112, 0.18 at 16). Over 35 writes that is under 0.4 us a chunk, which covers the 17 us that the additions fell short; it is well inside the bounds of -1.4 and +2.9. Rivals (a), (c) and (d) fall with it.
- **ScalarE's copy of z:** hidden, as forecast. In the shown chunk it runs from 1899.26 to 1899.85 while TensorE turns `uc` until 1899.89, and ScalarE takes up the turned `uc` at 1899.92; TensorE's wait for `utc` ahead of `z_cross` is 43.2 us in all in both kernels.
- **Part 2, the wait for `leafm` gone:** alone in the kernel before, yes, 73 us (experiment 2, forecast 79). In the changed kernel the wait was 64.4 and 13.4 us in two executions, and the order is worth some 25 to 35. The step "wanted in the next chunk: nothing" is where it was too sure: `grams` is held until the chunk's end, and in the profile with the long wait the queue stood 94.5 us for it ahead of the next leaf scatters. That this is the cause is argued and not shown: with each group waiting for its own load only, the wait for `leafm` is 0 and 3.7 us (experiments 4 and 6), but 123.8 in experiment 12. In its effect that is a mild form of rival (e); the expert weights that (e) names were not looked into.
- **Part 3, the step that missed:** the term "some 170 go into the new waits". The walk had VectorE wait 1.3 us at each of levels 2 and 3, 2.6 x 64 = 166 us in all. VectorE's wait for level sums is 127.2 and 115.9 us, and was 139.7 before: it fell. Two things lie in this.
  The walked chunk was not a mean one. It had waited 0.34, 0.48 and 0.52 us for its level sums [rows 7], 1.34 us, where the mean is 139.7 / 64 = 2.18. The walk's sum corrected the wait for `leafm` to its mean, but not these. That alone is 0.84 x 64 = 54 us that the forecast lacked.
  The other 39 to 50 us are level waits that came shorter than 1.3 us; between 1100 and 3100 us of the second profile levels 2 and 3 make VectorE wait 0.56 and 0.96 us in the mean, where it was 0.73 and 1.27 before. The walk took TensorE's durations from the profile before, at its clock: 3.41 us for four state sums at 1.2 GHz in front of the kn copies, where the second profile of after has 1.88 at 2.4 GHz. In that stretch these four ran at 2.4 GHz in 52 of 53 chunks, and in 21 of 47 before. This is the likeliest cause, but it is not shown. In the kernel before, level 2's wait is 0.79 us in the mean of the 21 chunks at 2.4 GHz and 0.68 in the 22 that were close to 1.2 GHz, so there the clock did not set it, and experiment 11 raised the clock to 0.900 and took only 8 us off the level waits.
- **The wait for the Silu,** 0.9 us a chunk: in the mean right (32.8 to 91.0 and 111.2 us, 0.9 and 1.2 a chunk more). In the shown chunk it is absent, which is 0.8 us of what the walk missed there.
- **The sum:** VectorE's idle time was forecast to grow by 90 us (331 - 241), from 761 to 851. In the first profile it is 845.5 (3438.7 - 2593.2). There the late `leafm` and the Silu took the place of the level waits that didn't come, so a right sum hid a wrong step: luck. In the second profile it is 758.8 (3366.2 - 2607.4).
- **The rule weighed against part 1:** the Trainium skill's "VectorE: DVE Perf Modes", section "The TRN2 errata — SBUF-src ops pay a fixed extra latency per instruction", has 58 cycles from SBUF and 120 from PSUM; by it, as an estimate, every PSUM read would have been some 65 ns longer. `uc` and the leaf products read the bank that VectorE itself had just written, and no read is longer: the measured 269 and 181 ns stand against the clean 0.27 and 0.18 us of [rows 5].

The rival (b), ScalarE and TensorE as the late chain, is what remains to be gained: in the changed kernel VectorE still waits 116 to 127 us for level sums, and over half of what was gained at the Silu in experiments 5 and 6 went there (27 of 42 us, 31 of 52).

## What to carry to other kernels

Where VectorE and GpSimd work side by side, look for the same instruction at two lengths. One operand in PSUM takes the instruction out of GpSimd's way for about 10 ns a write, here 200 to 250 us out of 3690.
A walk through one chunk must be set against the mean chunk in every wait that it changes, not in one of them only: here that was worth 54 us. It should also not carry TensorE's durations over unseen from a profile in which it idled more, but be redone with those at the other level of the granted clock. Gains on one chain don't add up (73 alone, 25 to 35 on top), and a wait that hangs on DMA landings wants two profiles before it is explained.

## What the runs showed of the hardware

- While GpSimd multiplies in SBUF, VectorE's instructions with two SBUF operands run in step with GpSimd's, 0.43 us each from 80 to 112 elements, against 0.24 to 0.27 alone. With one operand in PSUM they don't.
- Idle transposes in TensorE's waits raised the mean granted clock from 0.863 to 0.900, and the kernel before was 40 us faster with them. In a kernel already at 0.917 the clock stayed (0.921) and the time rose by 110 us, with 120 us more of waiting for one DMA load.
- VectorE's additions that write a PSUM bank took about 10 ns more than products with the same sources that write SBUF (282 against 269 ns at 112 elements, 299 against 291 at 128); reading one operand from the bank that VectorE had just written cost nothing (0.27 us at 112 elements either way).
- The same kernel's wait for one load was 13 us in one execution and 64 in another, with 72.5 us between the spans of the two (3366.2 and 3438.7).
